# Router biases ahead of the logits, two-byte masks, zero products ahead of the adjacency, gated results summed in three bf16 parts

## The chip, the cores and the metric

One core of one Trainium2 chip runs the kernel. The metric is device time in microseconds of one execution; the kernel before has a median of 238.48 us over three runs (237.61 to 239.52).

## The reference

625 nodes with 256 features pass through a graph layer and then a mixture of experts, each with a residual:

```python
# graph part, on layernorm(x)
msg = edge_weight[:, None] * x[src]
out = segment_sum(msg, dst, 625) + (1.0 + eps[0]) * x
h = batchnorm(out @ W1 + b1); h = batchnorm(h @ W2 + b2)
x = x + h
# experts, on xf = layernorm(x): 64 experts, top 2
logits = xf @ Wr + br
topk_logits, topk_idx = top_k(logits, 2)
combine[token, topk_idx] = softmax(topk_logits)
for e in range(64):
    y = relu(xf @ W1[e] + b1[e]) @ W2[e] + b2[e]      # 256 -> 512 -> 256
    out = out + combine[:, e:e + 1] * y
x = x + out
```

All tensors are float32. There are 10000 edges. The experts' weights are 64 MiB and are read once.

## The kernel before

**Adjacency.** VectorE makes one-hot tiles of the edges, TensorE sums them (line 1046) into a 625 x 625 matrix in PSUM; meanwhile `xw` = layernorm(x) @ W1 is made. ScalarE (line 539) and VectorE (lines 771, 783) copy the matrix to `AT`, and TensorE multiplies it by `xw` (line 1103): four chains of five float32 products, each written in the trace as two instructions. TensorE waits for the copies between its last product of the build (line 1093) and line 1103. Two batch norms follow, the second product (line 1114), transposes back (line 1126), the residual and the layer norm. `keep_warm(bank, n)` (line 999) issues n float32 products of the identity, whose results are not used; `WARM` lists the counts.

**Router.** For each of five token tiles t, TensorE transposes the normed rows (line 1148), ScalarE copies them (line 562), and TensorE forms the logits of tile t-1 in PSUM: two float32 products (line 1135) and a third that adds the bias `br` from one row (line 1136). VectorE takes the top eight (`max`, `max_index`), builds the one-hot choices `Sel` in float32 (line 836), their sum `Mb` in bf16 (line 839), and signals `s_m`. TensorE transposes the biases `fb1` (line 1160), runs `keep_warm(5, 8)`, then counts ranks with `Mb` (lines 1165 to 1173). VectorE turns the counts into slot numbers, of which TensorE makes the table of tokens (line 1188) and of gates (line 1193). GpSimd gathers rows by indirect DMA (line 469).

**Units.** The experts are worked on in 16 units of four experts, 32 slots each, plus a unit 16 for the overflow. The weights come through a ring of 11 pairs of experts (1 MiB of `F1` and 1 MiB of `F2` each). SyncE refills a slot when the unit that used it is done: `F1` after `hidden` (`s_g1`), `F2` after `result` (`s_g2`). For unit c TensorE issues in this order, with `par` = c % 2:

- `hidden(c)` (line 1208) after the wait for `F1` and the gathered rows; VectorE copies the result (`copy_hidden`, line 918);
- `combine(c-1)` for token tiles 0 and 1 (line 1237);
- `hidden_T(c)` (line 1215); VectorE adds the bias (line 912), ScalarE applies relu (line 579);
- `combine(c-1)` for tiles 2 to 4; `rows_T(c+1)` (line 1201); `second_bias` (line 1220);
- `result(c)` (line 1227) after the relu; ScalarE copies it to `ys` (line 583).

`combine` adds the result to the five token tiles, which stay in PSUM banks 5 to 7, by a float32 product with a matrix `pick` (line 922), which holds the gate where slot and token meet. At c = 16 the whole `combine(15)` stands ahead of `hidden(16)`. After `combine(16)` VectorE adds the residual (line 987) and the output is stored.

Of the kernel before, what the change touches and what calls it, by code (L numbers as in the profile page):

```python
# [18 lines left out]
FP32 = mybir.dt.float32  # L19
# [19 lines left out]
PARTS = 3  # L39
# [23 lines left out]
def gnn_moe(nc, x, src, dst, ew, W1, b1, g1, be1, W2, b2, g2, be2, eps, Wr, br, F1, fb1, F2, fb2, out):  # L63
    ctx = ExitStack()
    with ctx:
# [6 lines left out]
        def region(name, words, tensors):  # L72
# [61 lines left out]
        ixf = sb("ixf", [NP, TOPK, NT])  # L134
# [28 lines left out]
        (Q,), (HIg,), (pick,) = region("windows", 2 * NODES, [  # L163
            [([EP, 2, BATCH * COLS], BF16)],
            [([NP, PARTS, TOPK * NT, ALL_UNITS], BF16)],
            [([128, 2, NT, NP], FP32)]])
# [12 lines left out]
        (e_src, e_dst, e_f, vec, brow), (Sel, slm, LO, HI, HIt), (hr, hn, iota_t) = region("edge_rows", 2361, [  # L179
            [([EROWS, EP], I32), ([EROWS, EP], I32), ([EROWS, 6, EP], FP32), ([NVEC, 128], FP32), ([1, EXPERTS], FP32)],  # L180
            [([NP, TOPK, NT, EXPERTS], FP32), ([NP, NT, EXPERTS], FP32),
             ([NP, TOPK * NT, 128], FP16), ([NP, TOPK * NT, ALL_UNITS], FP16),
             ([NP, TOPK * NT, ALL_UNITS], FP16)],
            [([128, 2, 4, 128], FP32), ([128, 2, HID], FP32), ([128, NODES + 1], FP16)]])
# [109 lines left out]
        s_yc = sem("result_copied")  # L294
        s_it = sem("token_numbers_made")
# [8 lines left out]
        def total(t):  # L304

            return ps[5 + t // 2][0:NP, (t % 2) * D:(t % 2 + 1) * D]
# [108 lines left out]
        def _(pool):  # L415
# [59 lines left out]
            for c in range(MAIN):  # L475
# [6 lines left out]
                if c == 1:  # L482
                    pool.wait_ge(s_gp, 1)
                    pool.iota(iota_t[:, 0:NODES].rearrange("p (t n) -> p t n", t=NT), pattern=[[1, NT], [NT, NP]], base=1, channel_multiplier=0,
                              allow_small_or_imprecise_dtypes=True).then_inc(s_it, 1)
# [18 lines left out]
        def _(act):  # L504
# [76 lines left out]
            def copy_result(c, par):  # L581
                act.wait_ge(s_g2, c + 1)
                act.activation(ys[:, par, :], ps[3][:, par * D:(par + 1) * D], ACT.Copy).then_inc(s_yc, 1)  # L583

            copy_rows(0, 0)
            for c in range(MAIN):
# [9 lines left out]
                copy_result(c, c % 2)  # L596

            any_over = act.value_load(oflag[0:1, 1:2], min_val=0, max_val=1)
            with act.If(any_over):
                with act.Fori(1, OVER_UNITS) as j:  # L600
                    used = act.value_load(oflag[0:1, bass.ds(j, 1)], min_val=0, max_val=1)
                    with act.If(used):
# [5 lines left out]
                        copy_result(c, 0)  # L608
# [7 lines left out]
        def _(dve):  # L616
# [206 lines left out]
            logits = [ps[3 - t // 4][0:NP, t % 4 * EXPERTS:(t % 4 + 1) * EXPERTS] for t in range(NT)]  # L823
# [5 lines left out]
            for t in range(NT):  # L829
# [3 lines left out]
            link(dve.tensor_copy(ixf[:, :, :], i8[:, :, 0:TOPK].rearrange("p t k -> p k t")))  # L833
            dve.wait_ge(s_cst, 5)
            experts = iota_c[0:NP, 0:EXPERTS].unsqueeze(1).to_broadcast([NP, TOPK * NT, EXPERTS])
            link(dve.tensor_tensor(Sel[:, :, :, :].rearrange("p k t e -> p (k t) e"), experts,
                                   ixf[:, :, :].rearrange("p k t -> p (k t)").unsqueeze(2).to_broadcast([NP, TOPK * NT, EXPERTS]),
# [82 lines left out]
            def make_pick(par, token, gate):  # L920

                dve.tensor_scalar(pick[:, par, :, :].rearrange("p t n -> p (t n)"),
# [397 lines left out]
```

## Time and profile before

| | us |
|---|---|
| median of 3 runs | 238.48 (237.61 to 239.52) |
| profiled execution, device time | 236.72 |
| its span in the trace | 235.0 |
| TensorE busy | 198.3 (84%) |
| VectorE busy | 99.2 (42%) |
| ScalarE busy | 43.0 (18%) |
| GpSimd busy | 27.2 (12%) |
| DMA | 76.69 MB, mean 326 GB/s |

The profiled execution's device time is 1.72 us over its span. The times of the rows are microseconds from the span's start. A busy engine is not yet the bound: the chain of work that ended last says what an end waited for, and the DMA row says whether weights still came at full rate then. PEclk is the clock that TensorE was granted: 1.00 is 2.4 GHz and 0.50 is 1.2 GHz.

### The profile page before, as it was taken

What the parts mean: (1) busy time and instruction counts of PE and PEld (TensorE: products, weight loads), DVE (VectorE), ACT (ScalarE), POOL (GpSimd) and SP (SyncE); (2) the same over time, 40 slices, a digit from 0 to 9 for tenths busy, and PEclk for the clock granted to TensorE, in tenths of its full rate; (3) what the DMA queues carried; (4) which work ended last, traced back from release to release, by engine and by line L of the source; (5) the groups of instructions that cost most, each with busy time, mean ns of one, the idle gap of its engine ahead of it and who ended that gap; (6) DMA issues with size and microseconds to landing.
All of it is one profiled execution on the core that took longest, in us unless ns stands there. A gap on an engine that the chain in (4) does not pass through costs nothing.

```text
span 235.0 us, 4295 instructions
## 1 busy us (share of the span) xinstructions
PE 198.3 (84%) x1677; PEld 131.2 (56%) x1678; DVE 99.2 (42%) x292; ACT 43.0 (18%) x96; POOL 27.2 (12%) x58
## 2 busy tenths in 40 slices
PE   4767966998779966799999999999999985949863
PEld 1656844676678953365566555665556642626342
DVE  3999944057863770332434423344123320303022
ACT  2005223022334000120221202212022102101010
POOL 5100000000000018402221022210220000000000
PEclk9999997799998898899999999999999999999999
DMA  4999999999411425799999999999999999999403
GB/s 104 298 409 406 410 409 407 409 410 408 178 48 74 172 56 199 191 370 390 418 409 411 409 409 408 414 416 418 409 409 409 406 410 410 407 418 417 186 1 112
DMA packets 21596, 76.69 MB, mean 326 GB/s; under 512 B 2341, under 2 KB 3055, under 8 KB 21574
## 3 DMA queue, kind: packets, MB, share of 16 engines
q1 hardware_dynamic: 20304, 73.26, 79.5%
q0 software_dynamic: 816, 2.23, 3.0%
q10 hardware_dynamic: 452, 0.90, 1.2%
q8 instruction: 15, 0.25, 0.4%
q14 instruction: 9, 0.06, 0.1%
HBM read 75.08 MB, written 1.30 MB: 325 GB/s over the span
## 4 chain that ended last, share of the span: by engine, by line
PE 70%; DVE 15%; issue 6%; ACT 4%; DMA 2%; SPq 0%; DVEq 0%; POOLq 0%; ACTq 0%
PE banks L1237 17%; PE banks L1227 14%; PE banks L1208 13%; PE banks L1103 6%; PE banks L1215 4%; PE banks L1220 4%; PE banks L1059 2%; PE banks L1046 2%; DVE onehot_sources L713 2%; PE banks L1201 2%; PE banks L999 2%; DMA xn_or_hT<-xf_rows,idx 2%; PE banks L1135 1%; DMA edge_rows<-in_edge_weight 1%; DVE st L792 1%
## 5 line engine op out<-in xcount | busy, mean ns | idle before, releaser
L918 DVE COPY edge_rows<-banks 128x512 f32<-128x512 f32 x17 | 11.8, 692 | 80.8 <-PE banks L1208 80.8
L1237 PE MATMUL banks<-adjacency,windows 128*125 128x256 f32 x170 | 43.6, 389 | 1.3 <-ACT adjacency L583 1.3
L1237 PEld LDWEIGHTS banks<-adjacency,windows 128*125 128x125 f32 x170 | 29.5, 188 | 17.8 <-issue 14.8
L1208 PE MATMUL banks<-w_ring,onehot_sources 128*32 128x512 f32 x224 | 31.9, 621 | 7.5 <-issue 6.9
L1227 PE MATMUL banks<-w_ring,edge_rows 128*32 128x256 f32 x448 | 30.9, 382 | 0.7 <-ACT edge_rows L579 0.7
L469 POOL DMA_INDIRECT xn_or_hT<-xf_rows,idx x17 | 18.1, 1067 | 89.9 <-PE banks L1201 54.7
L579 ACT ACTIVATE edge_rows<-nT_xw 128x512 f32<-128x512 f32 x17 | 10.7, 631 | 75.9 <-DVE nT_xw L912 75.9
L1227 PEld LDWEIGHTS banks<-w_ring,edge_rows 128*32 128x32 f32 x448 | 14.8, 109 | 12.4 <-issue 5.4
L1208 PEld LDWEIGHTS banks<-w_ring,onehot_sources 128*32 128x32 f32 x224 | 8.3, 112 | 19.2 <-issue 17.5
L912 DVE TENSOR_TENSOR nT_xw<-banks,b1T 128x512 f32<-128x512 f32 x16 | 11.1, 691 | 14.5 <-PE banks L1215 14.5
L999 PE MATMUL banks<-ident 128*128 128x128 f32 x114 | 15.8, 298 | 0.0
L1046 PE MATMUL banks<-onehot_sources 125*128 125x60 bf16 x240 | 11.4, 214 | 4.9 <-DVE onehot_sources L713 3.4
L1103 PE MATMUL banks<-adjacency,nT_xw 125*128 125x360 f32 (+1 forms) x40 | 13.7, 510 | 2.0 <-ACT adjacency L539 2.0
L999 PEld LDWEIGHTS banks<-ident 128*128 128x128 f32 x114 | 14.9, 211 | 0.1
L1046 PEld LDWEIGHTS banks<-onehot_sources 125*128 125x128 bf16 x240 | 10.5, 112 | 6.1 <-issue 6.1
L1215 PEld LDWEIGHTS banks<-ident,edge_rows 128*128 128x128 f32 x68 | 9.5, 210 | 7.2 <-DVE edge_rows L918 6.6
L1215 PE MATMUL banks<-ident,edge_rows 128*128 128x128 f32 x68 | 12.0, 300 | 1.7 <-DVE edge_rows L918 1.7
L583 ACT ACTIVATE adjacency<-banks 128x256 f32<-128x256 f32 x17 | 6.5, 383 | 36.1 <-PE banks L1227 36.1
L1103 PEld LDWEIGHTS banks<-adjacency,nT_xw 125*128 125x128 f32 x40 | 9.0, 229 | 6.3 <-issue 2.4
L461 POOL COPY adjacency<-ident 64x128 f32<-64x128 f32 x16 | 4.4, 283 | 61.8 <-PE banks L1103 45.8
L1220 PE MATMUL banks<-fb2s,adjacency 64*128 64x256 f32 x32 | 11.1, 428 | 0.0
L713 DVE TENSOR_TENSOR onehot_sources<-windows,gnn_parameters 125x480 bf16<-125x480 bf16 x30 | 10.4, 399 | 0.0
(194 smaller groups left out, 214.6 us busy)
## 6 DMA issues: line engine op xcount, KB each, us to landing
w_ring<-in_L_ffn_W SPq DMA_DIRECT2D x54, 1024.0 KB, 18.7
adjacency<-in_L_ffn_W SPq DMA_DIRECT2D x3, 1024.0 KB, 18.9
gnn_parameters<-in_L_ffn_W SPq DMA_DIRECT2D x3, 1024.0 KB, 19.0
onehot_sources<-in_L_ffn_W SPq DMA_DIRECT2D x2, 1024.0 KB, 14.6
nT_xw<-in_L_ffn_W SPq DMA_DIRECT2D x2, 1024.0 KB, 12.0
w_ring<-in_L_ffn_W SPq DMA_DIRECT2D x4, 512.0 KB, 13.9
onehot_sources<-in_L_ffn_W SPq DMA_DIRECT2D x2, 512.0 KB, 15.9
nT_xw<-in_L_ffn_W SPq DMA_DIRECT2D x2, 512.0 KB, 14.1
```

The lines of the kernel that those rows point to most:

```text
L469: pool.indirect_dma_start(out=xg[:, s, :], out_offset=None, in_=xf_dram, in_offset=bass.IndirectOffsetOnAxis(ap=column, axis=0), bounds_ch ...
L713: ins = dve.tensor_tensor(cells(Qw[:, buf, k, :]), cells(Q[:, buf, :]), spread(eW[:, k, cols, :], COLS), ALU.mult)
L912: dve.tensor_tensor(hb[:, :, :].rearrange("p j (h n) -> p j h n", h=PER), ps[2][:, 0:512].rearrange("p (j h n) -> p j h n", j=4, h=PER), b ...
L918: dve.tensor_copy(hn[:, par, :], ps[1][:, 0:HID]).then_inc(s_hnc, 1)
L999: mm(ps[bank][:, 384:512], idt[:, :], idt[:, :], start=True, stop=True)
L1046: ins = mm(banks[:, bass.ds(place, COLS)], LO_e[:, buf, j, :], Qw[:, buf, k, j * COLS:(j + 1) * COLS], start=False, stop=False, skip_group ...
L1103: ins = mm(h_bank(0, o, c)[:, 0:b - a], xw[:, s, o * 128:(o + 1) * 128], AT[0:NP, s, a:b], start=(s == 0), stop=(s == NT - 1))
L1208: ins = mm(ps[1][rows, 0:HID], xgT[:, par, k, rows], w1e(home, h)[:, k * HID:(k + 1) * HID], start=(k == 0), stop=(k == 1))
L1215: ins = pe.transpose(ps[2][:, j * 128:(j + 1) * 128], hn[:, par, j:HID:4], idt[:, :])
L1220: mm(ps[3][:, par * D:(par + 1) * D], chosen, fb2s[:, :], start=True, stop=False, skip_group_check=True)
L1227: ins = mm(ps[3][rows, par * D:(par + 1) * D], hr[:, par, j, rows], w2e(home, h)[:, j * D:(j + 1) * D], start=False, stop=(j == 3), skip_g ...
L1237: ins = mm(total(t), pick[:, par, t, :], ys[:, par, :], start=(isinstance(c, int) and c == 0 and t % 2 == 0), stop=False, skip_group_check ...
```

## The change

- **Zeros.** Six products of a bf16 zero tile (512 columns) into bank 7 stand between the signal `s_adj` and the waits for the copies of the adjacency.
- **Router biases.** Two products write the bias row into banks 5 and 4 for all five tiles, ahead of the 17 products of `keep_warm(6, WARM[2])`; the logits accumulate onto them. The logits lie in banks 5 and 4, and `keep_warm` uses banks 6 and 3 in their place. Line 1136 is gone.
- **Masks.** `ixf` and `Sel` are float16, and the comparison runs over pairs, in the form of line 885.
- **Results in three parts.** ScalarE's copy multiplies by the gate (`scale=gate`). VectorE splits `ys` into three bf16 parts `yp` (new `split_result`, four linked instructions), ahead of `copy_hidden` of the next unit. `pick` is a bf16 one-hot matrix of 128 columns a tile, without the gate. `combine` has 15 bf16 products in place of 5 float32 ones, and waits for `s_yp`.
- **Order at the end.** At c = 16 `combine(15)` is split around `hidden_T(16)` as in the other units.

```diff
@@ -131,7 +131,7 @@
-        ixf = sb("ixf", [NP, TOPK, NT])
+        ixf = sb("ixf", [NP, TOPK, NT, 2], FP16)
...
@@ -160,10 +160,10 @@
-        (Q,), (HIg,), (pick,) = region("windows", 2 * NODES, [
+        (Q,), (HIg,), (pick, yp) = region("windows", 2 * NODES, [
-            [([128, 2, NT, NP], FP32)]])
+            [([128, 2, NT, 128], BF16), ([128, PARTS, D], BF16)]])
...
@@ -303,7 +305,7 @@
-            return ps[5 + t // 2][0:NP, (t % 2) * D:(t % 2 + 1) * D]
+            return ps[5 + t // 2][:, (t % 2) * D:(t % 2 + 1) * D]
...
@@ -481,7 +483,7 @@
-                    pool.iota(iota_t[:, 0:NODES].rearrange("p (t n) -> p t n", t=NT), pattern=[[1, NT], [NT, NP]], base=1, channel_multiplier=0,
+                    pool.iota(iota_t[:, :, :], pattern=[[1, NT], [NT, 128]], base=1, channel_multiplier=0,
...
@@ -578,9 +580,9 @@
-            def copy_result(c, par):
+            def copy_result(c, par, gate):
-                act.activation(ys[:, par, :], ps[3][:, par * D:(par + 1) * D], ACT.Copy).then_inc(s_yc, 1)
+                act.activation(ys[:, par, :], ps[3][:, par * D:(par + 1) * D], ACT.Copy, scale=gate).then_inc(s_yc, 1)
...
@@ -593,7 +595,9 @@
                     act.wait_ge(s_cb, c - 1)
-                copy_result(c, c % 2)
+                if c == 0:
+                    act.wait_ge(s_gxc, 1)
+                copy_result(c, c % 2, slot_gate[:, c:c + 1])
 
...
@@ -820,7 +824,7 @@
-            logits = [ps[3 - t // 4][0:NP, t % 4 * EXPERTS:(t % 4 + 1) * EXPERTS] for t in range(NT)]
+            logits = [ps[5 - t // 4][0:NP, t % 4 * EXPERTS:(t % 4 + 1) * EXPERTS] for t in range(NT)]
...
@@ -830,11 +834,12 @@
-            link(dve.tensor_copy(ixf[:, :, :], i8[:, :, 0:TOPK].rearrange("p t k -> p k t")))
+            link(dve.tensor_copy(ixf[:, :, :, :], i8[:, :, 0:TOPK].rearrange("p t k -> p k t").unsqueeze(3).to_broadcast([NP, TOPK, NT, 2])))
-            experts = iota_c[0:NP, 0:EXPERTS].unsqueeze(1).to_broadcast([NP, TOPK * NT, EXPERTS])
-            link(dve.tensor_tensor(Sel[:, :, :, :].rearrange("p k t e -> p (k t) e"), experts,
-                                   ixf[:, :, :].rearrange("p k t -> p (k t)").unsqueeze(2).to_broadcast([NP, TOPK * NT, EXPERTS]),
+            pairs = [NP, TOPK * NT, EXPERTS // 2, 2]
+            link(dve.tensor_tensor(Sel[:, :, :, :].rearrange("p k t (e two) -> p (k t) e two", two=2),
+                                   iota_c[0:NP, 0:EXPERTS].rearrange("p (e two) -> p e two", two=2).unsqueeze(1).to_broadcast(pairs),
+                                   ixf[:, :, :, :].rearrange("p k t two -> p (k t) two").unsqueeze(2).to_broadcast(pairs),
...
@@ -917,11 +922,20 @@
-            def make_pick(par, token, gate):
-
-                dve.tensor_scalar(pick[:, par, :, :].rearrange("p t n -> p (t n)"),
-                                  iota_t[:, 0:NODES], token, gate,
-                                  ALU.is_equal, ALU.mult).then_inc(s_pk, 1)
+            def make_pick(par, token):
+
+                dve.tensor_scalar(pick[:, par, :, :], iota_t[:, :, :], token, None, ALU.is_equal).then_inc(s_pk, 1)
+
+            def split_result(c, par):
+
+                y = ys[:, par, :]
+                dve.wait_ge(s_yc, c + 1)
+                if c >= 1:
+                    dve.wait_ge(s_cb, c)
+                link(dve.tensor_copy(yp[:, 0, :], y))
+                link(dve.tensor_tensor(y, y, yp[:, 0, :], ALU.subtract))
+                link(dve.tensor_copy(yp[:, 1, :], y))
+                dve.tensor_tensor(yp[:, 2, :], y, yp[:, 1, :], ALU.subtract).then_inc(s_yp, 1)
...
@@ -948,6 +962,8 @@
+                if c >= 1:
+                    split_result(c - 1, (c - 1) % 2)
...
@@ -956,12 +972,13 @@
                     dve.wait_ge(s_cb, c - 1)
-                make_pick(c % 2, slot_tok[:, c:c + 1], slot_gate[:, c:c + 1])
+                make_pick(c % 2, slot_tok[:, c:c + 1])
                 if 2 <= c < 11:
                     over_biases(0)
+            split_result(MAIN - 1, (MAIN - 1) % 2)
             any_over = dve.value_load(oflag[0:1, 1:2], min_val=0, max_val=1)
...
@@ -1092,6 +1117,8 @@
 
+            for _ in range(6):
+                mm(ps[7], zero[:, 0:128], zero[:, :], start=True, stop=True)
             pe.wait_ge(s_eva, 1)
...
@@ -1126,17 +1153,20 @@
                         ins.then_inc(s_bt, 1)
+            pe.wait_ge(s_cst, 5)
+            pe.wait_ge(s_rt, 32)
+            for bank, n in ((5, 4), (4, 1)):
+                mm(ps[bank][0:NP, 0:n * EXPERTS], ones_f[0:1, 0:NP], brow[:, :].unsqueeze(1).to_broadcast([1, n, EXPERTS]),
+                   start=True, stop=False, skip_group_check=True)
             keep_warm(6, WARM[2])
                 pe.wait_ge(s_ntc, NT + t + 1)
-                place = ps[3 - t // 4][0:NP, t % 4 * EXPERTS:(t % 4 + 1) * EXPERTS]
+                place = ps[5 - t // 4][0:NP, t % 4 * EXPERTS:(t % 4 + 1) * EXPERTS]
                 for k in range(2):
-                    mm(place, nT[:, k, t * NP:(t + 1) * NP], wrs[:, k, :], start=(k == 0), stop=False)
-                return mm(place, ones_f[0:1, 0:NP], brow[:, :], start=False, stop=True)
-
-            pe.wait_ge(s_cst, 5)
-            pe.wait_ge(s_rt, 32)
+                    ins = mm(place, nT[:, k, t * NP:(t + 1) * NP], wrs[:, k, :], start=False, stop=(k == 1), skip_group_check=True)
+                return ins
+
             for t in range(NT):
...
@@ -1149,7 +1179,7 @@
-                    keep_warm(4, 1)
+                    keep_warm(6, 1)
...
@@ -1232,32 +1262,31 @@
                     pe.wait_ge(s_pk, c + 1)
-                    pe.wait_ge(s_yc, c + 1)
+                    pe.wait_ge(s_yp, c + 1)
                 for t in tiles:
-                    ins = mm(total(t), pick[:, par, t, :], ys[:, par, :], start=(isinstance(c, int) and c == 0 and t % 2 == 0),
-                             stop=False, skip_group_check=True)
+                    for k in range(PARTS):
+                        ins = mm(total(t), pick[:, par, t, :], yp[:, k, :],
+                                 start=(isinstance(c, int) and c == 0 and t % 2 == 0 and k == 0), stop=False, skip_group_check=True)
                     if last and t % 2:
 
-            keep_warm(5, WARM[6])
+            keep_warm(3, WARM[6])
             pe.wait_ge(s_bic, 1)
                 par = c % 2
-                if c == UNITS:
-                    combine(c - 1, (c - 1) % 2)
                 for pair in (2 * c, 2 * c + 1):
                 hidden(c, par)
-                if 1 <= c < UNITS:
+                if c >= 1:
                     combine(c - 1, (c - 1) % 2, range(2))
                 hidden_T(c, par)
-                if 1 <= c < UNITS:
+                if c >= 1:
                     combine(c - 1, (c - 1) % 2, range(2, NT))
                     rows_T(c + 1, (c + 1) % 2, (c + 1) % XG, 16 * ((c + 1) // XG + 1))

...
```

## Rows read from the trace of the kernel before

**Rows 1.** The page's slices of the span (5.875 us each): granted clock, GB/s.

```profile
PEclk9999997799998898899999999999999999999999
GB/s 104 298 409 406 410 409 407 409 410 408 178 48 74 172 56 199 191 370 390 418 409 411 409 409 408 414 416 418 409 409 409 406 410 410 407 418 417 186 1 112
```

**Rows 2.** Chain that ended last, units 8 to 16: start, length (us), piece of work.

```profile
151.77 1.72 PE banks L1208 x16
...
159.13 1.72 PE banks L1208 x16
...
188.45 1.16 issue
...
197.10 2.75 issue
...
207.34 3.02 issue
...
218.50 2.39 PE banks L1237 x10
...
226.01 1.97 PE banks L1227 x32
```

**Rows 3.** TensorE by microseconds: stretch, busy (x), granted clock, DMA share, GB/s.

```profile
37.00:38.00 1.00, 0.00 (x0) 0.82 1.01 401
...
44.00:45.00 1.00, 1.00 (x4) 0.76 1.01 406
...
75.00:76.00 1.00, 1.00 (x6) 0.60 0.00 0
...
92.00:93.00 1.00, 1.00 (x8) 0.63 0.39 107
```

**Rows 4.** The same view near the end of the weights' stream.

```profile
221.00:222.00 1.00, 1.00 (x12) 1.00 0.17 70
```

**Rows 5.** The chain again, from the adjacency's build to the first unit.

```profile
22.08 1.38 PE banks L1046 x24
...
38.62 13.67 PE banks L1103 x40
...
72.14 0.35 PE banks L1136 x2
...
75.15 3.61 PE banks L999 x16
...
91.92 3.38 PE banks L1208 x16
```

**Rows 6.** Timeline, adjacency, masks, a unit, the end: start, length, instruction [idle before].

```profile
38.62 7.73 PE L1103 MATMUL banks<-adjacency,nT_xw 125*128 125x360 f32 x17 [1.98 <-ACT adjacency L539]
...
77.10 0.49 DVE L839 TENSOR_TENSOR Mb<-edge_rows 125x320 bf16<-125x320 f32 x1
...
78.38 0.23 PEld L1165 LDWEIGHTS banks<-Mb,tri 125*125 125x125 bf16 x1
...
159.26 0.38 ACT L583 ACTIVATE adjacency<-banks 128x256 f32<-128x256 f32 x1 [2.14 <-PE banks L1227]
...
160.99 0.69 DVE L918 COPY edge_rows<-banks 128x512 f32<-128x512 f32 x1 [3.83 <-PE banks L1208]
...
229.73 0.69 DVE L987 TENSOR_TENSOR w_ring<-xs,banks 125x512 f32<-125x512 f32 x1 [4.07 <-PE banks L1237]
```

**Rows 7.** Groups by line and shape: busy us, mean ns | idle before.

```profile
L836 DVE TENSOR_TENSOR edge_rows<-iota_c,ixf 125x640 f32<-125x640 f16 x1 | 0.8, 825 | 0.0
...
L885 DVE TENSOR_TENSOR edge_rows<-iota_c,lhf 125x640 f16<-125x640 f16 x2 | 0.9, 484 | 0.0
...
L852 DVE TENSOR_TENSOR nT_xw<-cum,nT_xw 125x64 f32<-125x64 f32 x1 | 0.2, 224 | 0.0
...
L689 DVE CAST gnn_parameters<-gnn_parameters 125x160 bf16<-125x160 f32 x1 | 0.2, 243 | 0.0
...
L549 ACT ACTIVATE nT_xw<-banks,nrm 128x265 f32<-128x265 f32 x1 | 0.6, 567 | 0.0
```

More of the change, by code:

```diff
@@ L177, in gnn_moe @@
             [([128, 2, 4 * D], FP32)]])
-        (e_src, e_dst, e_f, vec, brow), (Sel, slm, LO, HI, HIt), (hr, hn, iota_t) = region("edge_rows", 2361, [
+        (e_src, e_dst, e_f, vec, brow), (Sel, slm, LO, HI, HIt), (hr, hn, iota_t) = region("edge_rows", 2368, [
             [([EROWS, EP], I32), ([EROWS, EP], I32), ([EROWS, 6, EP], FP32), ([NVEC, 128], FP32), ([1, EXPERTS], FP32)],
-            [([NP, TOPK, NT, EXPERTS], FP32), ([NP, NT, EXPERTS], FP32),
+            [([NP, TOPK, NT, EXPERTS], FP16), ([NP, NT, EXPERTS], FP32),
              ([NP, TOPK * NT, 128], FP16), ([NP, TOPK * NT, ALL_UNITS], FP16),
              ([NP, TOPK * NT, ALL_UNITS], FP16)],
-            [([128, 2, 4, 128], FP32), ([128, 2, HID], FP32), ([128, NODES + 1], FP16)]])
+            [([128, 2, 4, 128], FP32), ([128, 2, HID], FP32), ([128, NT, 128], FP16)]])
         (xnp,), (hT,), (xg,) = region("xn_or_hT", NT * D, [
@@ L294, in gnn_moe @@
         s_yc = sem("result_copied")
+        s_yp = sem("result_parts_ready")
+        s_rs = sem("overflow_result_step")
         s_it = sem("token_numbers_made")
@@ L607, in _ @@
                         act.wait_ge(s_cb, c + 2)
-                        copy_result(c, 0)
+                        copy_result(c, 0, over_tok[:, 1:2])
                         act.nop()
@@ L976, in _ @@
                         dve.wait_ge(s_b1o, j * 2)
-                        make_pick(0, over_tok[:, 0:1], over_tok[:, 1:2])
+                        make_pick(0, over_tok[:, 0:1])
                         copy_hidden(c, 0)
                         bias_hidden(c, b1o[:, :, :])
+                        dve.wait_ge(s_yc, c + 1)
+                        dve.tensor_copy(yp[:, 0, :], ys[:, 0, :]).then_inc(s_rs, 1)
+                        dve.wait_ge(s_rs, j * 3 - 2)
+                        dve.tensor_tensor(ys[:, 0, :], ys[:, 0, :], yp[:, 0, :], ALU.subtract).then_inc(s_rs, 1)
+                        dve.wait_ge(s_rs, j * 3 - 1)
+                        dve.tensor_copy(yp[:, 1, :], ys[:, 0, :]).then_inc(s_rs, 1)
+                        dve.wait_ge(s_rs, j * 3)
+                        dve.tensor_tensor(yp[:, 2, :], ys[:, 0, :], yp[:, 1, :], ALU.subtract).then_inc(s_yp, 1)
                         dve.wait_ge(s_cb, c + 3)
@@ L1175, in ranks @@
                 return ins
-            keep_warm(5, WARM[3])
+            keep_warm(3, WARM[3])
             pe.wait_ge(s_cst, 5)
@@ L1181, in _ @@
             ranks(4, NT).then_inc(s_rk, 1)
-            keep_warm(5, WARM[4])
+            keep_warm(3, WARM[4])
             for m in range(TOPK * NT):
@@ L1189, in _ @@
             ins.then_inc(s_ix, 1)
-            keep_warm(5, WARM[5])
+            keep_warm(3, WARM[5])
             pe.wait_ge(s_gp, 1)
```

## The prediction, made before the changed kernel was run

> **What bounds the kernel now.** I read the slices first. GB/s stands near 410 from the start to about 58 us, falls away, and stands near 410 again from about 106 us to 217 us [rows 1]: the first fill of the ring, a pause while it is full, and a second stream that starts when unit 0 frees its first slots. The chain of waits then says who is late. From unit 8 to unit 9 a round takes 159.13 - 151.77 = 7.36 us [rows 2]. A unit's weights are 4 MiB, which at 410 GB/s take 10.2 us. So the units run on stock, and at units 13 to 15 the stock is gone: TensorE stands 1.16, 2.75 and 3.02 us with no instruction to wait for, 6.93 us in all, on weights still arriving [rows 2]. From there DMA sets the pace. Its end is the start of the refill plus a fixed amount of bytes. Two kinds of edit therefore reach the end: one that makes unit 0's `hidden` end earlier, which moves the whole stream one for one, and one that shortens what follows the last weights. What shortens a middle round is worth nothing, and what lengthens one is paid from the 6.93 us first.
>
> The microsecond view shows the clock. It falls at about 37.8 us (0.82 of that microsecond) and rises at about 44.5, falls at 75.2, and falls again at 92.3 [rows 3]. Each fall follows a stretch in which TensorE idled or ran small products.
>
> **Zeros ahead of the adjacency.** TensorE idles 1.98 us before line 1103 [rows 6], and the clock falls in this gap; the 40 products then take 13.67 us [rows 5]. From 38.62 to 44.48 they run at half speed: 5.86 us, which at 2.4 GHz would be 2.93. Six products of 512 columns take 6 x 512 / 2.4 = 1.28 us at the upper level and 2.56 us at the lower. In the first case the wait for the copies hides them with 0.7 us to spare; in the second they end 0.6 us late. No row shows whether these products hold the clock. At best the whole 2.93 us go, at worst 0.6 us are added. I take the best end, since the float32 identity products of line 999 precede the stretches at full clock elsewhere and the zeros fill most of the gap. **-2.9 us** (between -2.9 and +0.6). The stage is on the chain [rows 5], and nothing else was due: the ring's fill ends after it either way.
>
> **Router biases.** Line 1136 costs 0.35 us a tile on the chain [rows 5], five tiles: 1.75 us. Two wide products (256 and 64 columns, float32, some 0.55 us at four passes a column) go ahead of 17 `keep_warm` products, which end 1.2 us before the normed rows come, so they are hidden; if not, 0.55. What could be late next in the loop is ScalarE's copy of the transposed tile. It takes 0.38 us, and TensorE's own period drops from 1.11 to 0.75 us, so it stays covered.
>
> **Masks.** `Sel` took 825 ns; line 885, of the same size with everything two bytes wide and paired, takes 484 [rows 7]: -0.34. `Mb` reads 320 elements, 0.49 us [rows 6]; with two-byte inputs it should take line 885's 484 ns less 320 elements at half a nanosecond each, 0.32: -0.16 or so. `sly` keeps its float32 operand and its time. But `Mb` is not what line 1165 waited for: `Mb` ended at 77.59, the first rank product loaded at 78.38 [rows 6]. In between stood `keep_warm(5, 8)`, whose 16 records take 3.61 us [rows 5] mostly at the half clock, against half of that at the upper. In the changed kernel this block starts 1.75 us earlier, at 73.4, and ends at 75.2 with the full clock or 77.0 with the half. `Mb` is ready at 77.59 - 1.75 - 0.50 = 75.34. Biases and masks together give 78.38 - 75.45 = -2.93 or 78.38 - 77.0 = -1.4. I take **-2.6 us**, nearer to the first, because the stretch of small products that precedes the block is now 1.75 us shorter.
>
> **Unit 0.** Its `hidden` took 3.38 us [rows 5], against 1.72 in a later unit [rows 2], with the clock down at 92.3 [rows 3]. The change does nothing to the gap ahead of it. By shifting the work it may move the fall away (-1.5) or keep it. I take 0.
>
> **A middle round.** `combine` falls from ten records in 2.39 us [rows 2] to 15 bf16 products of 256 columns, 0.107 us each at 2.4 GHz: 1.60 us. As a bound from above, 24 bf16 products of 60 columns, each with its own weights, take 1.38 us [rows 5], 0.058 each; with 196 columns more, 0.139, or 2.09 us for 15. Against that stand ScalarE's `scale` operand and the split. ScalarE's copy took 0.38 us [rows 6]; with a scale and a bias operand 265 columns take 0.567 [rows 7], so one operand adds about 0.09: 0.47 us. The split is two copies and two subtractions of 256 elements. For subtractions, 64 elements take 224 ns and 640 take 825 [rows 7], 1.04 ns an element, so 0.42 us; a float32 to bf16 copy of 160 takes 243 ns [rows 7], so 0.34 for 256 at that slope. Sum with three hand-overs: 1.62 us, between 1.0 and 2.2. VectorE works in order, and `copy_hidden(c)` is queued behind the split, and behind that `hidden_T(c)` on TensorE. After `result(c-1)` the chain becomes 0.1 + 0.47 (ScalarE) + 0.05 + 1.62 (split) + 0.05 + 0.69 (copy, [rows 6]) + 2.5 (from that copy's end to `result`, below) + 1.9 (`result`) = 7.4 us. TensorE's own work is less than that. So the round stays at 7.4, now bound by the hand-overs; **0 us**, and covered by 6.93 us.
>
> On the two copies the Trainium skill speaks otherwise. VectorE: DVE Perf Modes, "Mode 2×_2P", says a single-source copy between SBUF tiles takes two float32 elements a cycle. By that each copy would be an estimated 0.2 us, the split 1.34, and the forecast 0.3 us lower. No row here has a float32 copy of that kind without a broadcast, so this trace neither agrees nor disagrees.
>
> **The end.** `hidden(16)` started at 218.50 + 2.39 = 220.89, behind the whole `combine(15)`, and `result(16)` at 226.01 [rows 2], 5.12 us later; less `hidden` at 1.9 and the copy at 0.7, 2.5 us lie between copy and `result`. Now `hidden(16)` follows `result(15)` at about 217.9 (218.50 less the copy of 0.38 and two hand-overs), some 0.4 less as `combine(14)` is shorter on TensorE. The split of unit 15 ends 2.2 us after `result(15)`, at 219.7, `copy_hidden(16)` at 220.5, and `result(16)` starts at 223.0: -3.0. DMA permits this: the stream has 70 GB/s left in the microsecond from 221 [rows 4], its last stragglers landing by about 222. Then the new work is naked: +0.09 on ScalarE and +1.62 for the split. The final `combine` gives some of it back: the first two tiles are there after 6 x 0.107 in place of 4 x 0.215, after which VectorE's three additions (0.69, 0.69 and 0.41 us, the first in [rows 6]) set the end: -0.3. **-1.6 us**, between -3 (short split) and 0 (long split and a clock that falls in the longer pause).
>
> **Sum.** -2.9 - 2.6 - 1.6 = -7.1 us: the profiled execution's 236.72 becomes 229.6. That execution is 1.76 us under the median of the runs, 238.48; nothing in the trace says which part of it was lucky, so I subtract from the median: **231.4 us**.
>
> **The rivals.**
>
> - The zeros don't hold the clock ahead of line 1103. For: before them comes over a microsecond of idle and then only the small products of line 1046. Against: the gap is mostly filled. Price +2.9 to +3.5: about 234.6. Chance 0.17.
> - The clock falls in the router or inside `keep_warm(5, 8)`, as at 75.2 before, and the rank products wait for that block: the -1.4 end, 232.6. Chance 0.15.
> - Unit 0 escapes the half clock: -1.5, 229.9. Chance 0.18.
> - Slower than before: the hand-overs in a round grow past the stock. A round longer by x costs 14x - 6.93 at the stream and about 2x at the end; against 7.1 us of gain this decides at x = 0.9, a round of 8.3 us. If each of the four split instructions took the 0.69 us of the 512-column copy [rows 6], x = 1.24, and the time would be 231.4 + 10.4 + 2.5 = 244. Against it: the rows for 160 and 64 elements. Chance 0.04.
> - The change does not shorten the end: the split and a low clock in the last `combine` eat the 3.0 us, 233.0. Chance 0.06.
>
> My forecast as it stands has 0.40. A measurement of this kernel can tell about 1% from no change, 2.4 us: under 236.1 counts as faster. Only the first rival joined with one or two others reaches 236 to 237, about 0.06. So faster 0.90, same 0.06, slower 0.04. The range runs from unit 0's gain with a short split, 228.8, to the first rival with something lost beside it, 235.0.
>
> **What would show each step.** Line 1103's 40 products in about 10.7 us and PEclk at 1.00 around 38 to 44 us; no small products between the logits, and the first rank product about 5.8 us earlier on the span's axis than 78.38; VectorE's split at about 1.6 us; a round of 7.4 us while the stock lasts; waits at units 13 to 15 of about 7 us together; `result(16)` about 8.5 us earlier than 226.01. I am wrong if the stream does not start earlier with unit 0, if rounds pass 7.9 us, or if the clock moves its falls onto the chain elsewhere.

## The result, and the profile after

The changed kernel has a median of 233.5 us over four runs (229.72 to 235.94), the kernel before 238.76 over its four, with a ratio of 0.9696 and a 95% interval of 0.963 to 0.9762. The ratio leaves out runs more than 1.5% above the fastest of their kernel, here 233.92 and 235.94 us; the other two, 229.72 and 233.07, have a mean of 231.4. The forecast was 231.4 with a range of 228.8 to 235.0. The profiled execution took 229.72 us with a span of 228.0, against 236.72 and 235.0: 7.0 us less, where the sum had said 7.1. The two agree better than their terms do, as the points below show.

The page's slices answer to [rows 1]. The slices are 5.7 us long now. The second stream of weights (the refill of the ring) has 322 GB/s in slice 17, which begins at 91.2 us, where the kernel before had 191 in its slice from 94.0 us.

```profile
PEclk9999999999979979799999999999999999799995
GB/s 95 260 402 407 411 407 406 409 412 405 348 82 58 166 191 100 322 369 387 414 411 408 409 412 407 418 413 419 409 409 412 408 408 408 410 412 413 302 1 115
```

The chain of waits answers to [rows 2] and [rows 5] (start, length, piece). Lines 1103, 999, 1208, 1227 and 1237 of the kernel before are now 1130, 1024, 1238, 1257 and 1268.

```profile
39.04 10.77 PE banks L1130 x40
...
71.99 1.98 PE banks L1024 x16
...
87.62 1.96 PE banks L1238 x16
...
92.74 3.40 PE banks L1257 x32
...
153.15 1.91 PE banks L1257 x32
...
160.54 1.91 PE banks L1257 x32
...
191.78 3.02 issue
194.80 3.04 PE banks L1238 x16
...
203.31 1.68 issue
204.99 1.93 PE banks L1238 x16
...
217.65 1.97 PE banks L1257 x32
...
221.90 1.93 PE banks L1268 x12
```

The adjacency product is 2.9 us shorter. Unit 0 starts 4.3 us earlier (91.92 to 87.62) and its `hidden` ends 5.7 us earlier. A round is 7.39 us. TensorE waits for weights in two places, 4.70 us in all, where it waited in three (6.93 us). `hidden(15)` starts 5.4 us earlier than before (210.36, where the wait of 3.02 ended [rows 2]), and `result(16)` 8.4 us earlier.

By microseconds (stretch, busy, granted clock, DMA share, GB/s) the clock now stays up in the adjacency and falls in five other places before the output, where [rows 3] had three. Three of them are shown: ahead of the router, in `hidden(14)` and in the last `combine`.

```profile
37.00:38.00 1.00, 0.84 (x5) 1.00 1.02 410
62.00:63.00 1.00, 1.00 (x9) 0.67 0.24 98
...
195.00:196.00 1.00, 1.00 (x12) 0.73 1.04 414
222.00:223.00 1.00, 1.00 (x10) 0.89 0.07 16
```

The groups by line and shape (busy, mean ns) answer to [rows 7]: the scaled copy, two of the four instructions of the split (the second cast, L937, took 294 ns like L935, the second subtraction, L938, 425), and the two masks.

```profile
L585 ACT ACTIVATE adjacency<-banks,slot_gate 128x256 f32<-128x256 f32 x17 | 8.1, 474 | 36.2 <-PE banks L1257 36.2
L936 DVE TENSOR_TENSOR adjacency<-adjacency,windows 128x256 f32<-128x256 f32 x17 | 7.2, 426 | 0.6
L935 DVE CAST windows<-adjacency 128x256 bf16<-128x256 f32 x17 | 5.0, 294 | 47.8 <-ACT adjacency L585 47.8
L840 DVE TENSOR_TENSOR edge_rows<-iota_c,ixf 125x640 f16<-125x640 f16 x1 | 0.5, 492 | 0.0
L844 DVE TENSOR_TENSOR Mb<-edge_rows 125x320 bf16<-125x320 f16 x1 | 0.3, 325 | 0.0
```

### The profile page after: what moved, and what is told of

Same layout as the page of the kernel before. It is cut to its first block, busy times and chain, and to the rows that moved or that the text cites. A ratio compares the mean times of both kernels' runs of the same rounds, so it can differ in the third digit from the quotient of the medians.

```text
span 228.0 us, 4541 instructions
## 1 busy us (share of the span) xinstructions
PE 189.7 (83%) x1761; PEld 125.3 (55%) x1763; DVE 118.3 (52%) x360; ACT 43.0 (19%) x96; POOL 27.1 (12%) x58
## 4 chain that ended last, share of the span: by engine, by line
PE 60%; DVE 22%; issue 7%; ACT 6%; DMA 3%; SPq 0%; DVEq 0%; ACTq 0%; POOLq 0%
PE banks L1257 15%; PE banks L1268 14%; PE banks L1130 5%; PE banks L1250 4%; PE banks L1245 4%; PE banks L1238 4%; PE banks L1024 3%; ACT adjacency L585 3%; PE banks L1084 3%; DVE adjacency L936 3%; DVE windows L938 3%; PE banks L1071 2%; DVE windows L935 2%; DVE windows L937 2%; PE banks L1231 2%
## 5 line engine op out<-in xcount | busy, mean ns | idle before, releaser
L1268 PE MATMUL banks<-windows 128*128 128x256 bf16 x255 | 34.5, 279 | 10.4 <-DVE windows L938 10.3
L1268 PEld LDWEIGHTS banks<-windows 128*128 128x128 bf16 x255 | 24.4, 100 | 28.5 <-issue 25.7
L1257 PE MATMUL banks<-w_ring,edge_rows 128*32 128x256 f32 x448 | 32.3, 397 | 0.7 <-ACT edge_rows L581 0.7
L935 DVE CAST windows<-adjacency 128x256 bf16<-128x256 f32 x17 | 5.0, 294 | 47.8 <-ACT adjacency L585 47.8
L581 ACT ACTIVATE edge_rows<-nT_xw 128x512 f32<-128x512 f32 x17 | 10.7, 630 | 73.4 <-DVE nT_xw L917 73.4
L1257 PEld LDWEIGHTS banks<-w_ring,edge_rows 128*32 128x32 f32 x448 | 15.4, 112 | 12.9 <-issue 6.0
L1024 PE MATMUL banks<-ident 128*128 128x128 f32 x114 | 17.1, 313 | 0.0
L1024 PEld LDWEIGHTS banks<-ident 128*128 128x128 f32 x114 | 16.0, 224 | 0.2
L585 ACT ACTIVATE adjacency<-banks,slot_gate 128x256 f32<-128x256 f32 x17 | 8.1, 474 | 36.2 <-PE banks L1257 36.2
L1071 PEld LDWEIGHTS banks<-onehot_sources 125*128 125x128 bf16 x240 | 10.5, 112 | 6.1 <-issue 6.1
L1245 PE MATMUL banks<-ident,edge_rows 128*128 128x128 f32 x68 | 11.3, 288 | 0.9 <-DVE edge_rows L923 0.9
L1130 PE MATMUL banks<-adjacency,nT_xw 125*128 125x360 f32 (+1 forms) x40 | 10.8, 428 | 0.6 <-ACT adjacency L541 0.6
```

Source lines behind the costliest of these rows:

```text
L1024: mm(ps[bank][:, 384:512], idt[:, :], idt[:, :], start=True, stop=True)
L1071: ins = mm(banks[:, bass.ds(place, COLS)], LO_e[:, buf, j, :], Qw[:, buf, k, j * COLS:(j + 1) * COLS], start=False, stop=False, skip_group ...
L1130: ins = mm(h_bank(0, o, c)[:, 0:b - a], xw[:, s, o * 128:(o + 1) * 128], AT[0:NP, s, a:b], start=(s == 0), stop=(s == NT - 1))
L1245: ins = pe.transpose(ps[2][:, j * 128:(j + 1) * 128], hn[:, par, j:HID:4], idt[:, :])
L1257: ins = mm(ps[3][rows, par * D:(par + 1) * D], hr[:, par, j, rows], w2e(home, h)[:, j * D:(j + 1) * D], start=False, stop=(j == 3), skip_g ...
L1268: ins = mm(total(t), pick[:, par, t, :], yp[:, k, :], start=(isinstance(c, int) and c == 0 and t % 2 == 0 and k == 0), stop=False, skip_gr ...
```

## The experiments

### The changed kernel again

No edit. 

> The changed kernel once more, unaltered, since its four runs went from 229.7 to 235.9 us. My theory: the spread comes from where the clock falls, so runs with a lower mean granted clock are longer, and nothing else differs: median 233, ratio 0.97 to 0.98, waits on weights at units 13 to 15 present again. Rival: the spread comes from DMA, then span and clock would not go together and the stream's end would move against unit 0's start.

Measured: 231.24 us median (228.97 to 232.85, six runs), ratio 0.9664 (0.9602 to 0.9727). The two shortest of its six runs (228.97 and 229.19) have the highest mean clocks, 0.967 and 0.975; the other four lie between 0.948 and 0.956 without any order (230.73 at 0.951, 232.85 at 0.955). So the clock explains a part of the spread, and the mean clock of a run does not say whether its falls lay on the chain. In the profiled execution the clock fell elsewhere than in the first trace: at 36.0 us, just before the zeros, and again at 223.8 us, in the last `combine` (chain of waits):

```profile
39.88 10.54 PE banks L1130 x40
...
89.29 1.96 PE banks L1238 x16
...
206.78 1.92 PE banks L1238 x16
...
223.71 2.72 PE banks L1268 x12
```

The zeros then ran at the half clock and the product started 0.8 us later than in the first trace, but it ran at the full clock all the same. TensorE waited for weights ahead of all of units 13, 14 and 15 here, 1.71, 3.06 and 1.39 us, 6.16 in all.

The rival has a part, too. The time that the weights need can be read as the stretch from the end of `hidden(0)`, which restarts the stream, to the start of `hidden(15)`, which waits for weights near its end: 91.25 to 206.78 here, 115.5 us; 115.1 in the kernel before and 115.4 in the changed kernel's first trace. Of the thirteen traces in which TensorE waits for weights at unit 15, eleven have 115.1 to 115.8 us, one has 114.5 (the first with float32 `combine`, below) and one 117.0 (the one with other counts of `keep_warm`). So the stream takes the same time whatever the rounds do, but for two executions, where it moves the end by 1 to 2 us.

### The zeros alone

```diff
+            for _ in range(6):
+                mm(ps[7], zero[:, 0:128], zero[:, :], start=True, stop=True)
             pe.wait_ge(s_eva, 1)
             pe.wait_ge(s_evd, 1)
```

> The kernel before with the six zero products alone. Theory: the clock holds from 37 to 45 us, line 1103's products take 10.8 us in place of 13.7, and unit 0 starts 2.5 to 2.9 us earlier: ratio 0.988. Rival: later keep_warm blocks or a later fall of the clock take it back, ratio 1.00 while the adjacency stage is still 2.9 us shorter.

Measured: 236.69 us median (234.43 to 241.01), ratio 0.9897 (0.9836 to 0.9958). The product has its 2.9 us (chain of waits, below). But in the profiled execution, the longest of the six, unit 0 starts where it did before the change: the clock fell at 68.3 us, in the router, and stayed down for 10 us; `hidden(0)` and `result(0)` ran slow as well.

```profile
38.60 10.77 PE banks L1105 x40
...
91.97 3.50 PE banks L1210 x16
```

The gain in the median, 2.0 us, lies between no gain and the 2.9 of the stage, near the theory's ratio, but the trace shows the rival. The zeros hold the clock in the adjacency in each of the ten traces that have them (10.54 to 10.78 us); the four traces without them have 13.44 to 13.68. What they give at the end depends on where the next falls come. Fewer products, or products of something other than zeros, were not tried.

### The order of the last unit alone

```diff
-                if c == UNITS:
-                    combine(c - 1, (c - 1) % 2)
-                if 1 <= c < UNITS:
+                if c >= 1:
```

> The kernel before with combine(15) alone put around hidden_T(16), as in the other units, still in float32. Theory: hidden(16) starts when result(15) has ended, result(16) starts 2.5 to 3.0 us earlier against unit 15, nothing else moves: -2.5 to -2.9 us, ratio 0.989. Rival: the last weights then arrive too late (hidden(16) or result(16) waits on DMA) and under 1 us is left, ratio 0.996 or more.

Measured: 234.77 us (233.33 to 237.17), ratio 0.9863 (0.9798 to 0.9928). Theory holds in the trace, of which the chain of waits is shown: `hidden(16)` follows `result(15)` with no wait between, and from the start of `hidden(15)` to the end of VectorE's last addition it takes 229.17 - 210.72 = 18.45 us, against 231.61 - 210.36 = 21.25 before: -2.8. The median is 3.9 us under that of the kernel before beside it; the ratio's interval stands for 1.7 to 4.8 us.

Two more rows of the kernel before's timeline, on which this and a later comparison rest, are its router's first transpose and its last two additions (which end at 230.59 + 1.02 = 231.61):

```profile
68.41 0.41 PE L1148 MATMUL banks<-ident,xn_or_hT 125*128 125x125 f32 x2 [1.19 <-DVE xn_or_hT L819]
...
230.59 1.02 DVE L987 TENSOR_TENSOR w_ring<-xs,banks 125x512 f32<-125x512 f32 x2 [0.18 <-PE banks L1237]
```

The kernel with the new order:

```profile
210.72 1.92 PE banks L1208 x16
216.35 1.86 PE banks L1227 x32
218.23 1.92 PE banks L1208 x16
```

### The changed kernel with float32 `combine`

The scale in ScalarE's copy, `split_result` and `yp` are taken out, `pick` holds the gate again in float32, and

```diff
-                    for k in range(PARTS):
-                        ins = mm(total(t), pick[:, par, t, :], yp[:, k, :], ...
+                    ins = mm(total(t), pick[:, par, t, :], ys[:, par, :], ...
```

> The changed kernel with combine in float32 as before (no gate in ScalarE's copy, no split, pick with the gate), but with the zeros, the router's biases and masks and the new order at the end. Theory: the bf16 parts gain nothing in the middle rounds, which stand behind weights, and cost about 1.4 us at the end (split 1.6 and scale 0.1 against 0.3 given back), so this is 1.4 us faster than the changed kernel: ratio 0.965 where the changed kernel has 0.970. Rival: the bf16 parts carry a part of the gain (shorter rounds start the refill without gaps), and this is 1 us slower than the changed kernel.

Measured: 229.97 us (227.42 to 231.59), ratio 0.9669 (0.9613 to 0.9726); beside it, on the same chip, the changed kernel had 231.24 and a ratio of 0.9664. The medians differ by the 1.3 us expected, the ratios not at all, so the times do not show what the bf16 parts cost; the traces below do. A second time, on another chip: 

> The version with float32 combine a second time (unaltered), on another chip, as the base for the next two. Median 230 us, ratio 0.966; from hidden(15) to the end of the span 21.9 us if the clock holds there.

Measured: 228.15 us (227.24 to 231.40), ratio 0.9529 (0.9487 to 0.9571), the best of all; there was no changed kernel beside it. Here is the chain of waits of the first run; from its last row's start VectorE adds for 1.02 us:

```profile
203.81 1.92 PE banks L1214 x16
...
221.26 0.69 DVE w_ring L988
```

From `hidden(15)` to the last addition it takes 18.5 us in both runs (203.81 to 222.28, 204.59 to 223.07), against 19.9 in the changed kernel's first trace (204.99 to 224.91) and 20.7 in its second (206.78 to 227.51).

### Longer rounds on purpose

To see whether a round's length reaches the end, units 1 to 12 of the changed kernel got more work on VectorE ahead of `copy_hidden`, `n` times:

```diff
+                if isinstance(c, int) and 1 <= c <= 12:
+                    for _ in range(n):
+                        link(dve.tensor_copy(pad[:, :], ps[1][:, 0:96]))
                 dve.tensor_copy(hn[:, par, :], ps[1][:, 0:HID]).then_inc(s_hnc, 1)
```

With n = 1: 

> The changed kernel with one more short VectorE copy (96 columns to a spare tile, linked, an estimated 0.25 us) ahead of copy_hidden in units 1 to 12. Each of these rounds grows by about 0.25 us, 3 us in all. Theory: the units run on stock, TensorE's waits on weights at units 14 and 15 (4.7 us in the changed kernel) shrink by 3 us and the time stays, ratio 0.97 against before. Rival: the rounds are on the path by themselves, the time grows by 3 us, ratio 0.982.

Measured: 232.71 us (231.90 to 233.35), ratio 0.976 (0.9694 to 0.9825). Rounds are 7.64 us in the chain of waits.

```profile
88.05 1.96 PE banks L1242 x16
...
132.91 1.91 PE banks L1261 x32
140.55 1.91 PE banks L1261 x32
...
202.78 3.01 issue
205.79 3.55 PE banks L1242 x16
```

Only one wait on weights is left on the chain, of 3.01 us. The copies put in 3.1 us; the waits were 4.70 us in the changed kernel's first trace and 6.16 in its second. From the end of `hidden(0)` to `hidden(15)` it takes 205.79 - 90.01 = 115.8 us, as in the traces without the copies, where the rival would have 118.5. So in the trace the 3.1 us are taken from the waits. The median, 1.5 us over that of the changed kernel's second set with overlapping intervals, lies between theory and rival and does not tell them apart.

With n = 6: 

> The same with six such copies: rounds longer by about 1.5 us, 18 us in all over 12 rounds. Theory: the first 4.7 us to 5.5 us are taken from the waits, which vanish, and the rest shows, about +12 us: ratio 1.02 (243 us). Rival (rounds on the path): +18 us, 249 us; rival (weights pace everything): no change, 232 us.

Measured: 255.7 us (253.46 to 256.75), ratio 1.0702 (1.062 to 1.0784). All waits on weights are gone. The spare copies took 0.257 us each, and rounds took 9.0 to 9.1 us where the clock held and 10.5 to 10.7 in six of the twelve, where it fell (chain of waits):

```profile
123.00 1.91 PE banks L1261 x32
132.10 1.91 PE banks L1261 x32
142.65 1.91 PE banks L1261 x32
```

From the start of `result(0)` to that of `result(12)` it takes 213.99 - 94.24 = 119.75 us, against 182.79 - 94.40 = 88.39 in the changed kernel's second trace: 31.4 more. About 20.5 of it are twelve rounds longer by 1.7, 9.3 the six falls, 1.6 a fall in `result(0)`. Off come that trace's 6.16 us of waits and 1.6 for its `hidden(14)`, which ran at the half clock: 23.6, against 253.9 - 230.5 = 23.4 in the spans. The stock is there and is used up first; the expectation of +12 us had left out the falls inside the rounds, which the changed kernel's middle rounds do not have.

### The masks alone, the router's biases alone

The masks alone are the diff's lines on `ixf` and `Sel`. 

> The kernel before with the two-byte masks alone. Theory: Sel takes 0.49 and Mb 0.33 us, Mb is ready 0.5 us earlier after the max. If the clock falls inside keep_warm as it did before, the first rank product starts no earlier, 9.9 us after the first transposed tile of the router as before, and the masks gain nothing; if it doesn't fall there, the masks' 0.5 us and the block's 1.7 us both show as up to 0.9 us. Rival: the rank products waited for Mb in the kernel before, and start 0.5 us earlier in either case.

Measured, one run: 238.76 us. The timeline:

```profile
68.61 0.40 PE L1149 MATMUL banks<-ident,xn_or_hT 125*128 125x125 f32 x2 [0.45 <-DVE xn_or_hT L819]
...
76.97 0.32 DVE L840 TENSOR_TENSOR Mb<-edge_rows 125x320 bf16<-125x320 f16 x1
...
78.65 0.17 PEld L1166 LDWEIGHTS banks<-Mb,tri 125*125 125x125 bf16 x1
```

`Mb` is ready at 77.29, and its first reader still starts at 78.65, 10.0 us after the router's first transpose, as before (68.41 to 78.38 [rows 6]). Alone the masks gain nothing: `keep_warm(5, 8)` at the half clock covers them.

The biases alone are the diff's lines on `brow`, `place` and the banks. 

> The kernel before with the router's biases alone moved ahead of keep_warm. Theory: the period of a tile drops from 1.11 to 0.75 us or less, and max of the last tile comes 1.75 us or more earlier after the first transposed tile (6.16 us there in the kernel before, 4.3 now); the move may push the 17 products of keep_warm past the normed rows, then the first transposed tile comes later than 68.4 us by up to 1.4 us. Rival: ScalarE's copies set the period, 5.3 us or more.

Measured, one run: 233.96 us.

```profile
69.12 0.38 PE L1151 MATMUL banks<-ident,xn_or_hT 125*128 125x125 f32 x2
...
72.60 0.96 DVE L827 MAX8 m<-banks 125x8 f32<-125x64 f32 x5 [4.24 <-PE banks L1140]
75.87 0.49 DVE L839 TENSOR_TENSOR Mb<-edge_rows 125x320 bf16<-125x320 f32 x1
76.47 0.13 PEld L1168 LDWEIGHTS banks<-Mb,tri 125*125 125x125 bf16 x1 [0.77 <-issue]
```

From the first transpose to the end of the last `max` it takes 4.4 us (6.4 before), to the rank product 7.35 (9.97 before), and now that product waits for `Mb`. The first transpose itself is 0.7 us later than before, though the adjacency's product ended 0.5 us earlier in this trace: the 17 products of `keep_warm` ran at the half clock (5.7 us in the timeline). So the biases uncover the masks: the two together make 6.86 us in the changed kernel, 0.49 less than the biases alone, where the masks alone gave nothing.

### Attempts to hold the clock elsewhere

On the version with float32 `combine`, other counts:

```diff
-WARM = (2, 6, 17, 8, 15, 5, 5)
+WARM = (2, 6, 12, 8, 15, 5, 10)
```

> The version with float32 combine (e4_no_split), with 12 in place of 17 keep_warm products ahead of the router and 10 in place of 5 ahead of unit 0's gathered rows. In e4_no_split the clock fell at 62.1 us, the 17 products took 5.6 us and the router's first transpose waited for them (1.4 us late). Theory: with 12 the transpose starts on time even at the half clock, and 10 fill the gap ahead of unit 0: 1 to 2 us faster than e4_no_split, median 228.5. Rival: the falls only move to another place of the chain and the median stays at 230.

Measured: 230.44 us (228.87 to 231.76), ratio 0.9659 (0.9602 to 0.9716). In its trace unit 0 starts 1.05 us earlier than in the first float32 trace (86.28 against 87.33), and `hidden(0)` and `result(0)` both run at the full clock. Nothing of it is left at unit 15, which starts 1.5 us later than there (chain of waits):

```profile
86.28 1.96 PE banks L1214 x16
...
202.33 2.96 issue
205.28 3.56 PE banks L1214 x16
```

The rival holds. The 2.5 us are lost in the stream: TensorE stood waiting for weights until 205.28. The stream's bulk ends earlier (254 GB/s in the microsecond from 212, against 434 in that trace), but thins out over more microseconds. What slowed the stream in this execution stays open. Ahead of the router the twelve products did as expected: at the half clock, too, the first transpose starts 0.7 us after VectorE begins on the normed rows (65.91 against 65.22), where it took 1.8 us with seventeen.

Products ahead of the waits for weights, and in the changed kernel eight more ahead of the last `combine`:

```diff
+                if c in (14, 15):
+                    keep_warm(4, 7)
                 for pair in (2 * c, 2 * c + 1):
                     pe.wait_ge(s_w1[pair % PAIRS], loads(pair))
```

> The version with float32 combine, and seven float32 products of the identity (1.5 us at the full clock, into the unused bank 4) ahead of the waits for weights of units 14 and 15. Theory: in these waits of 2 to 3 us TensorE idles and the clock falls in some executions (hidden 3.0 to 3.6 us in place of 1.9); the products hold it up, hidden(14) and hidden(15) take 1.9 us: 0.5 to 1 us faster in the median, 229.2. Rival: stragglers among the weights' transfers set the end in any case and the median stays at 230.

Measured: 230.31 us (228.44 to 231.35), ratio 0.9629 (0.9583 to 0.9675). `hidden(14)` and `hidden(15)` take 1.93 us, as expected, and the time is no better; beside the same kernel without the products (0.9529, up to 0.9571) it is worse by its interval, but that kernel had 0.9669 in its first set. The theory of a gain falls, and whether there is a loss is not settled.

> The changed kernel (bf16 parts) with the same seven products ahead of the waits of units 14 and 15 and eight more after result(16), beside ScalarE's copy and the split. Theory: the last combine runs at the full clock (15 products in 1.6 us, against 2.7 us in one run of the changed kernel), and from hidden(15) to the end of the span it takes 22.7 us, still 0.8 to 1.0 more than with float32 combine, the naked split: median 0.8 us over e10. Rival: with the clock held the bf16 parts cost nothing, 21.9 us.

Measured: 231.72 us (228.14 to 232.68), ratio 0.9622 (0.9555 to 0.9689). The median is 1.4 us over that of the float32 version beside it, but the ratios, 0.9622 and 0.9629, do not tell the two apart.

Its chain of waits, and a row of its timeline:

```profile
207.16 1.92 PE banks L1238 x16
```

```profile
225.67 1.02 DVE L1012 TENSOR_TENSOR w_ring<-xs,banks 125x512 f32<-125x512 f32 x2
```

With the clock held in the last `combine`, it takes 226.69 - 207.16 = 19.5 us from `hidden(15)` to the end of the last addition, 1.0 more than with float32 (18.5). In the first two traces of the changed kernel, where the clock fell there, it was 1.4 and 2.3 more. So in the traces the bf16 parts cost 1.0 us at the end by themselves, and 0.4 or 1.2 more by the pause that they open in front of the last `combine`.

## Why the prediction was right, and where its terms were not

**The frame** (refill start and tail count, middle rounds don't) held. Rounds went from 7.36 to 7.39 us where 7.4 was forecast, and 4.70 us of waits on weights are left where 7 were forecast. The stretch from the end of `hidden(0)` to `hidden(15)`, 115.1 to 115.8 us in eleven traces out of thirteen, the one with a spare copy in twelve of its rounds among them, is the forecast's "start of the refill plus a fixed amount of bytes". The run with six copies shows what happens when the waits are used up.

**The zeros**: -2.9 forecast, 10.77 against 13.67, right, and 10.54 to 10.78 in all ten traces. The reason was too narrow: in four of the ten the clock fell at 35 to 37 us, ahead of the zeros, and was back when the adjacency's product started. The prediction had given no gain to zeros at the half clock. In the changed kernel's second trace the product then started 0.8 us later than in the first (half of that was lost ahead of the zeros), but it took 10.54 us, 3.1 less than before.

**Biases and masks**: from the first transpose to the rank product -2.6 forecast, 9.97 to 6.86 = -3.1 measured. The step that failed is "which end 1.2 us before the normed rows come, so they are hidden". It took `keep_warm(6, 17)` at the full clock. It ran at the half clock from 62.3 us, 5.7 us in the timeline for 34 records, which took 3.96 before, and the first transpose stands behind it, while its input (VectorE, line 823) was ready at about 65.8. The row of the kernel before stands first:

```profile
63.25 3.96 PE L999 MATMUL banks<-ident 128*128 128x128 f32 x34
```

```profile
61.67 5.69 PE L1024 MATMUL banks<-ident 128*128 128x128 f32 x34
...
65.38 1.06 DVE L823 TENSOR_SCALAR xn_or_hT<-xs,mv,nrm 125x256 f32<-125x256 f32 x3
...
67.19 0.38 PE L1178 MATMUL banks<-ident,xn_or_hT 125*128 125x125 f32 x2
```

From VectorE's start on the normed rows to the first transpose it took 0.56 us before (67.85 to 68.41) and takes 1.81 now: 1.3 us given back, in a place that the prediction had costed at nothing or 0.55. Its rival of a clock that falls in the router came true in this block; the block that it named, `keep_warm(5, 8)`, ran at the full clock in all ten traces with the moved biases (1.98 us, 3.61 before).

**Unit 0**: taken at 0, chance 0.18 of -1.5. Measured -1.4 for `hidden(0)` (3.38 to 1.96) and +1.5 for `result(0)` (1.93 in the timelines of unit 0 where the clock held, 3.40 here). The gain is not an accident of one trace: all nine further traces whose router has the moved biases have 1.96, all four without them 3.33 to 3.54. Without them the clock falls at about 91 to 92 us, around the start of `hidden(0)`. With them it falls at 82 to 85 us, before unit 0, and is back when `hidden(0)` starts, or does not fall there at all (the trace with other counts). Why the fall comes earlier no run shows. The fall at 93.0 us, in `result(0)`, is another one, which some of the traces have, with and without the moved biases. Since `hidden(0)` is what restarts the stream, the stream gained the 1.4. The chance was much too low.

At the end of `hidden(0)` the terms are -2.9 - 3.1 + 1.3 - 1.4 = -6.1, and +0.4, since the adjacency's product itself started at 39.04 in place of 38.62, ahead of every edit: -5.7, as measured. At `hidden(15)` -5.4 are left, where -2.9 - 2.6 = -5.5 were forecast. That the two agree is luck: a gain taken at nothing and a loss taken at nothing stand against each other.

**The end**: -1.6 forecast, 21.25 to 19.92 = -1.3 measured to the last addition; from there to the end of the span it takes 3.1 us in place of 3.4, another -0.3. The order gives -2.8 (alone, in its own run) and the bf16 parts take back 1.0 to 2.3. The split was forecast at 1.62 us and takes 2 x 0.294 + 2 x 0.426 and hand-overs of 0.03, about 1.54; the scaled copy 0.47 forecast, 0.474 measured. For the copies the prediction had taken 0.34 us each, at the slope of the subtractions, 1.04 ns an element. The rows of this case say otherwise: 160 elements, read from a repeated source, took 243 ns [rows 7] and 256 take 294, 0.53 ns an element, while the subtractions go from 224 ns for 64 [rows 7] to 426 for 256, 1.05 ns an element. The copies thus run at twice the subtractions' rate, behind a fixed part of 0.16 us. The Trainium skill's rule (VectorE: DVE Perf Modes, "Mode 2×_2P") is two elements a cycle for such copies. Twice the subtractions' rate agrees with it; the prediction's estimate of 0.2 us from that rule was low, since it counted too little for the fixed part.

**The rivals**: in none of the ten traces did line 1130's products run at the half clock, and the rounds did not grow past the stock. Of the prediction's own signs of being wrong one came: the clock moved its falls onto the chain elsewhere, to `keep_warm(6, 17)`, `result(0)`, `hidden(14)` and the last `combine`. "The split and a low clock in the last `combine`" came true as a mechanism in both traces of the changed kernel, for 0.4 and 1.2 us. The median of the four runs is 2.1 us over the forecast and that of the next six 0.2 under it; the difference between the sets is the spread, of which the runs above explain a part. That the profiled execution, by 7.0 us, came within 0.1 of the sum is luck of the same kind.

## What to carry to other kernels

Ask of each stage whether it feeds a stream of transfers that paces the rest; only its start and what follows its end count, and a cheaper instruction in a round that stands behind weights buys nothing. Here the order of two calls (-2.8 us) was worth more than the cheaper arithmetic beside it, which cost 1.0 us or more in the traces where nothing hid its preparation. A block of filler products must be costed at both levels of the clock, since at the half level it can become what the next stage waits for.

## What the runs showed of the hardware

- Six products of a zero tile ahead of the adjacency were enough to run the stage behind them at the full clock in ten traces, also in the four where they ran at the half clock themselves (10.54 to 10.78 us); the four traces without them had the half clock for 5.4 to 5.9 us of that stage (13.44 to 13.68 us).
- The clock fell after waits of about 3 us on weights in most executions, not in all: in nine of the eleven traces that wait there without products in between, `hidden(14)` or `hidden(15)` took 2.5 to 3.6 us after a wait of 2.7 to 3.3 us, while in the kernel before it took 1.9 after 2.75 and 3.02 us. With seven products in the wait it took 1.9 in both traces, and the median was no lower.
- VectorE's float32 to bf16 copies within SBUF cost 0.53 ns an element (243 ns for 160, 294 for 256), its float32 subtractions 1.05 (224 ns for 64, 426 for 256).
- A [128,1] scale operand added 0.09 us to ScalarE's copy of 256 columns (383 to 474 ns).
